# One leaky of three tiles on VectorE and four pairs on ScalarE in the head loop of a graph-attention kernel

**Trace summary.** The page is one execution under the profiler, slowest core; times in us unless marked ns, Lnnn a source line. Parts: engine busy times, 40 slices in busy tenths (PEclk is TensorE's granted clock), DMA queues, the critical chain, the costliest instruction groups (busy, mean ns, idle before and its releaser), DMA issues.

```text
span 340.5 us, 5040 instructions
## 1 busy us (share of the span) xinstructions
PE 295.3 (87%) x2064; PEld 177.3 (52%) x2070; DVE 288.7 (85%) x337; ACT 241.5 (71%) x149; POOL 192.9 (57%) x152
## 2 busy tenths in 40 slices
PE   6985679898599899899899898998998989899980
PEld 3975549445265475464464464564564545533330
DVE  5477884879978999999999999999999944589964
ACT  3665267444996999999999999998999992320010
POOL 8921141229869589599599599599499130200021
PEclk9589999979979999999999999999999999979995
DMA  7992000002200010100200200200000000000001
GB/s 226 344 310 107 4 3 0 2 14 83 81 0 2 18 66 0 59 25 2 80 1 2 81 2 0 83 0 2 0 2 1 0 2 0 0 2 0 0 15 26
DMA packets 6364, 14.01 MB, mean 41 GB/s; under 512 B 3844, under 2 KB 3884, under 8 KB 6342
## 3 DMA queue, kind: packets, MB, share of 16 engines
q1 hardware_dynamic: 5412, 12.99, 11.3%
q0 software_dynamic: 480, 0.65, 0.7%
q10 hardware_dynamic: 450, 0.07, 0.1%
HBM read 13.24 MB, written 0.39 MB: 40 GB/s over the span
## 4 chain that ended last, share of the span: by engine, by line
DVE 52%; issue 20%; PE 14%; ACT 6%; POOL 5%; DMA 1%; SPq 0%; POOLq 0%; DVEq 0%
DVE Z L732 26%; DVE Z L820 6%; DVE Z L740 5%; PE PS L999 4%; ACT Z L442 3%; POOL Z L308 3%; POOL STAT L292 3%; DVE STAT L553 3%; PE PS L876 2%; ACT Z L453 2%; PE PS L869 1%; PE PS L861 1%; DVE CEN L557 1%; DVE SQ L561 1%; DVE NRM L584 1%
## 5 line engine op out<-in xcount | busy, mean ns | idle before, releaser
L308 POOL TENSOR_SCALAR Z<-ROW,B 128x1354 f32<-128x1354 f32 x88 | 146.8, 1679 | 41.5 <-PE PS L999 33.6
L732 DVE COPY_PREDICATED Z<-AT,PS 128x1354 f32<-128x1354 uint16 x88 | 141.9, 1695 | 6.2 <-PE PS L986 4.8
L999 PE MATMUL PS<-Z,XG 128*64 128x384 f32 (+2 forms) x704 | 136.2, 466 | 4.4 <-issue 2.7
L453 ACT ACTIVATE Z<-Z,NEGC 128x4062 f32<-128x4062 f32 (+2 forms) x40 | 110.3, 2778 | 7.5 <-DVE Z L740 6.7
L986 PE MATMUL PS<-TERMS,LHS 128*64 128x512 bf16 (+1 forms) x528 | 85.3, 361 | 15.3 <-DVE Z L732 15.2
L999 PEld LDWEIGHTS PS<-Z,XG 128*64 128x64 f32 (+1 forms) x704 | 65.0, 138 | 38.5 <-issue 22.4
L442 ACT ACTIVATE Z<-Z 128x4062 f32<-128x4062 f32 (+1 forms) x24 | 77.0, 3208 | 3.0 <-DVE Z L732 3.0
L986 PEld LDWEIGHTS PS<-TERMS,LHS 128*64 128x64 bf16 x528 | 36.4, 110 | 53.2 <-DVE Z L732 33.3
L292 POOL TENSOR_TENSOR STAT<-STAT 128x4 f32<-128x4 f32 (+1 forms) x12 | 11.6, 966 | 92.2 <-DVE STAT L565 92.2
L740 DVE SCALAR_TENSOR_TENSOR Z<-Z 128x2708 f32<-128x2708 f32 (+1 forms) x16 | 48.1, 3007 | 0.0
L1128 PE MATMUL PS<-Z,WH 128*65 128x512 f32 (+3 forms) x66 | 27.2, 570 | 0.3 <-DVE Z L820 0.3
(11 more groups left out here) (178 smaller groups left out, 227.1 us busy)
## 6 DMA issues: line engine op xcount, KB each, us to landing
Z<-in_adj_dram SPq DMA_DIRECT2D x10, 677.0 KB, 9.3
ROW<-a_rows_dram SPq DMA_DIRECT2D x7, 677.0 KB, 3.7
Z<-in_adj_dram SPq DMA_DIRECT2D x1, 391.4 KB
X<-in_x_dram SPq DMA_DIRECT2D x1, 320.0 KB
out_dram<-Y SPq DMA_DIRECT2D x2, 128.0 KB
ROW<-in_L_gnn_Qw_dram POOLq DMA_DIRECT2D x1, 128.0 KB, 5.8
ROW<-in_L_gnn_Kw_dram POOLq DMA_DIRECT2D x1, 128.0 KB, 6.3
ROW<-in_L_gnn_Vw_dram POOLq DMA_DIRECT2D x1, 128.0 KB, 7.1
```

The source lines that it names most:

```text
L308: nc.gpsimd.tensor_scalar(Z[:, t, 0:N], ROW0[h % 2][:, :], 1.0, B0[:, t, h:h + 1], ALU.mult, ALU.add).then_inc(z0_ready, 1)
L453: nc.scalar.activation(Z[:, lo:hi, 0:N], Z[:, lo:hi, 0:N], ACT.Exp, bias=NEGC[:, h:h + 1]).then_inc(p_ready, 1)
L732: nc.vector.copy_predicated(Z[:, t, 0:N], AT[:, t, 0:N].bitcast(U16), U[g % 2]).then_inc(z_ready, 1)
L999: ins = mm(out_ap, XG[0:k, t, :], lower(t, 6 * n + part, 6 * n + part + 2 * tiles - 1), start=first, stop=last)
```

**Timings so far.**

| | before |
|---|---|
| median of 2 runs | 343.11 us (342.13 to 344.08) |
| profiled execution, and its span | 342.52 us, 340.5 us |
| TensorE matmul busy | 295.3 us (87%) |
| VectorE busy | 288.7 us (85%) |
| ScalarE busy | 241.5 us (71%) |
| GpSimd busy | 192.9 us (57%) |
| picks (L732) | 88 instructions, 141.9 us |
| weighing (L999) | 704 matmuls for 88 tiles, 136.2 us |
| leaky on VectorE (L740) | 16 instructions, 48.1 us |
| ScalarE's prelu (L442) and exp (L453) | 24 and 40 instructions, 77.0 and 110.3 us |

**Computes.**

```python
def _L2_gnn_ref(atom_embeddings, edges, Qw, Qb, Kw, Kb, Vw, Vb, a, Pw, Pb):
    ...
    Q = atom_embeddings @ Qw + Qb
    K = atom_embeddings @ Kw + Kb
    V = atom_embeddings @ Vw + Vb
    S1 = jnp.einsum('id,kdh->ikh', Q, A1)
    S2 = jnp.einsum('jd,kdh->jkh', K, A2)
    kidx = jnp.clip(edges, 0, nb - 1)
    e = S1[rows[:, None], kidx] + S2[rows[None, :], kidx]
    valid = (edges >= 0)[..., None]
    e = jnp.where(valid, jax.nn.leaky_relu(e, negative_slope=NEG_SLOPE), 0.0)
    attn = jax.nn.softmax(e, axis=1)
    Vh = V.reshape(n, h, d)
    out = jnp.einsum('ijh,jhd->ihd', attn, Vh).reshape(n, h * d)
    return out @ Pw + Pb
...
x = _layernorm(x + _L2_gnn_ref(x, adj, ...), axis=-1)
```

**Patch.** The runs of tiles become (0,2), (2,4), (4,6), (6,8), (8,11): ScalarE does the leaky of the first eight tiles as four pairs, VectorE that of the last three in one instruction, and the exp follows the same runs. The orders of the four queues are woven anew: GpSimd writes tiles 6 to 9 of a head one turn earlier, VectorE picks tiles 5 and 6 one turn earlier, ScalarE does two exps of the head before at the start of a turn, TensorE's turn starts with the last product of a head, and the projecting back moves from behind the third weighing to in front of it. With that, the PSUM buffer for the projected sums is the other one, and the waits on it move by one tile.

```diff
--- before.py
+++ after.py
@@ -45,9 +45,9 @@
 NORM_STEPS = 8
 SKEW = (0, 6, 9)
 SKEW1 = 6
-RUNS = [(0, 3), (3, 6), (6, 8), (8, 10), (10, 11)]
-ON_DVE = (3, 4)
-ON_ACT = (0, 1, 2)
+RUNS = [(0, 2), (2, 4), (4, 6), (6, 8), (8, 11)]
+ON_DVE = (4,)
+ON_ACT = (0, 1, 2, 3)
 RUN_OF = [n for n, (lo, hi) in enumerate(RUNS) for t in range(lo, hi)]
 W0 = 3 * D + 1
 W2 = D + 1
@@ -159,7 +159,7 @@
 
         def back_banks(h):
 
-            first = 3 * (((h + 2) * T + 1 + 1) % 2)
+            first = 3 * (((h + 2) * T + 1) % 2)
             return PS[:, first:first + 2, 0:6 * W2]
 
         def group_bank(bank, n, width):
@@ -342,17 +342,18 @@
 
             pool.wait_ge(b0_sb, 1)
             for h in range(H + 1):
-                for t in range(6, 11):
-                    z0(h - 1, t)
+                z0(h - 1, 10)
                 if h == 1:
                     residual()
-                for t in range(3):
-                    z0(h, t)
+                z0(h, 0)
+                z0(h, 1)
                 added(h - 2)
-                for t in range(3, 6):
+                for t in range(2, 6):
                     z0(h, t)
                 if h == 0:
                     features_copy()
+                for t in range(6, 10):
+                    z0(h, t)
             for n in range(2 * len(GROUPS), 4 * len(GROUPS)):
                 rstd(n)
 
@@ -475,19 +476,19 @@
             act.wait_ge(guard_max, 1)
             nc.scalar.activation(NEGC[:, :], G2[:, :], ACT.Prelu, scale=-0.2, alpha=5.0).then_inc(guard_set, 1)
             for h in range(H + 1):
+                exp(h - 1, 3)
                 exp(h - 1, 4)
                 prelu(h, 0)
                 if h == 0:
+                    proj_copy()
                     act.wait_ge(guard_set, 1)
                 exp(h, 0)
+                prelu(h, 1)
                 sums_copy(h - 1)
-                prelu(h, 1)
-                if h == 0:
-                    proj_copy()
+                prelu(h, 2)
                 exp(h, 1)
-                prelu(h, 2)
+                prelu(h, 3)
                 exp(h, 2)
-                exp(h, 3)
             for n in range(2):
                 act.wait_ge(acc_mm, n + 1)
                 nc.scalar.activation(NUM2[:, n * 3 * P:(n + 1) * 3 * P], PS[:, 6 + n, 0:3 * P], ACT.Copy).then_inc(acc_sb, 1)
@@ -760,16 +761,15 @@
                 nc.vector.memset(PS[D:P, 7, 2 * P:3 * P], 1.0).then_inc(den_ones, 1)
 
             for h in range(H + 1):
-                for t in range(5, 11):
+                for t in range(7, 11):
                     pick(h - 1, t)
-                leaky(h - 1, 3)
                 scaled_sums(h - 2)
+                leaky(h - 1, 4)
                 pick(h, 0)
                 pick(h, 1)
                 if h == 0:
                     guards_found()
-                leaky(h - 1, 4)
-                for t in range(2, 5):
+                for t in range(2, 7):
                     pick(h, t)
 
             def output_step(k, n):
@@ -977,7 +977,7 @@
                 g = h * T + t
                 if g >= 2:
                     pe.wait_ge(z_ready, g - 1)
-                if h >= 2 and t == 1:
+                if h >= 2 and t == 0:
                     pe.wait_ge(num_scaled, h - 1)
                 if g == B1_FIRST // P:
                     pe.wait_ge(b1_in[1], 3 * 16)
@@ -1020,7 +1020,7 @@
                 if not 0 <= h < H - 1:
                     return
                 pe.wait_ge(acc_sb, h + 1)
-                pe.wait_ge(z_ready, (h + 2) * T + 0)
+                pe.wait_ge(z_ready, (h + 2) * T - 1)
                 for b in range(6):
                     ins = mm(back_banks(h)[:, b // 3, b % 3 * 2 * W2:(b % 3 + 1) * 2 * W2], NUM2[:, b * P:(b + 1) * P],
                              PROJ[:, h, :], start=True, stop=True)
@@ -1028,7 +1028,7 @@
 
             def between(h):
 
-                if h == 1:
+                if h == 0:
                     idle_work(7, 8, 384, 512)
 
             def projections():
@@ -1055,36 +1055,36 @@
             u1(0, 3)
             projections()
             pe.wait_ge(den_ones, 1)
-            for h in range(1, H + 2):
-                weigh(h - 2, 8)
+            for h in range(H + 1):
+                if h > 0:
+                    u1(h - 1, 10)
+                    sums_back(h - 2)
+                    weigh(h - 1, 2)
+                    u1(h, 0)
+                    weigh(h - 1, 3)
+                    u1(h, 1)
+                    weigh(h - 1, 4)
+                    weigh(h - 1, 5)
+                    weigh(h - 1, 6)
+                    u1(h, 2)
+                    weigh(h - 1, 7)
+                    u1(h, 3)
+                weigh(h - 1, 8)
                 between(h)
-                u1(h - 1, 4)
+                u1(h, 4)
                 between(h)
-                u1(h - 1, 5)
-                weigh(h - 2, 9)
+                u1(h, 5)
+                weigh(h - 1, 9)
                 between(h)
-                u1(h - 1, 6)
+                u1(h, 6)
+                weigh(h - 1, 10)
                 between(h)
-                u1(h - 1, 7)
-                weigh(h - 2, 10)
+                u1(h, 7)
                 between(h)
-                u1(h - 1, 8)
-                between(h)
-                u1(h - 1, 9)
-                weigh(h - 1, 0)
-                u1(h - 1, 10)
-                weigh(h - 1, 1)
-                u1(h, 0)
-                weigh(h - 1, 2)
-                sums_back(h - 2)
-                weigh(h - 1, 3)
-                weigh(h - 1, 4)
-                u1(h, 1)
-                weigh(h - 1, 5)
-                u1(h, 2)
-                weigh(h - 1, 6)
-                weigh(h - 1, 7)
-                u1(h, 3)
+                u1(h, 8)
+                weigh(h, 0)
+                u1(h, 9)
+                weigh(h, 1)
 
             pe.wait_ge(p_ready, len(RUNS) * H)
             for n in range(2):
```

**Effect.** Change in run time: -3.2%.

The change makes the kernel faster: 332.85 us (median of 11 runs, 331.17 to 333.86) against 343.55 us for the kernel before (10 runs), ratio 0.9684 with a 95% interval of 0.9651 to 0.9717. The forecast was 337.0 us with a range of 334.0 to 341.0; the direction was right, the gain of 10.7 us is three quarters larger than the 6.1 us that was forecast. The profiled execution took 331.34 us, with a span of 329.3 us.

A forecast was written before the change was run, and what follows sets the result against it. ScalarE's 24.2 us was taken to bound a head; -3.7 us (loop), -4.7 (first head) and +1.6 (tail) sum to -6.8, or 336.3 us. Small waits make it 337.0 us, 8 times in 10 between 334.0 and 341.0.

The forecast's parts named there:

- its bound on the loop: Head loop: ScalarE's 24.2 us bounds a head after the change, gaining 0.6 us a head, 3.7 us over six.
- VectorE as the bound before: Head loop of the kernel before: VectorE, showing no idle, sets the pace at 24.82 us a head.
- The size of the merged leaky: VectorE's three-tile leaky: 5.1 to 5.5 us in place of 6.35 for two, freeing 0.85 to 1.25 us.
- ScalarE's floor: ScalarE's own work per head: about 24.0 us before, plus some 0.2 us for a ninth activation, 24.2 us.
- ScalarE as the bound after: Head loop after the change: ScalarE at 24.2 us, no longer VectorE, limits a head.
- The first head: Start: ScalarE runs through without its waits, so the second head's first prelu starts near 104.3 us, 4.7 us earlier.
- The tail: End: three tiles wait for the last exp, about 1.3 us more; last head's ScalarE work 0.3 us longer.
- The feared reverse: TensorE's three weighings before the third product: VectorE waits 1.2 us per head, loop 26 us, time near 348 us.

**Why the prediction was wrong in size.**

The forecast had the direction and the instruction that pays. The step that failed is its bound on the loop: ScalarE's 24.2 us a head, which left 0.6 us a head to gain, where a head measured 23.6 us and the gain 1.2 us.

**The main cause.** VectorE set the time of a head before, and the one leaky of three tiles takes 4.38 us where the two took 6.35. A head fell from 24.82 to 23.62 us, 7.2 us over six heads. With the single leaky split in two again and nothing else changed, the two took 5.81 us, a head 24.66 us, and the kernel 339.67 in place of 332.85 us. So in the new order of the queues the merge is worth about 6.8 of the 10.7 us. The second head, which starts 4.65 us earlier, makes the rest, less 1.0 us that the end gives back. It pays only with VectorE's scaled sums ahead of it: with the leaky put ahead of them in the new kernel the time was 374.66 us, and with the merge alone in the old queues, where the leaky stood ahead too, it was 346.46 us against 343 us.

**VectorE as the bound before: right.** The forecast read from a head of 24.82 us without idle on VectorE that this engine set the pace. The runs agree: 1.4 us more leaky per head brought 1.0 us per head back.

**The size of the merged leaky: wrong.** The forecast took the one-tile leaky's 2.71 us, against 1.56 us alone, as mostly sharing with GpSimd that would be paid once more, and gave the merged one 5.1 to 5.5 us. It measured 4.38 us. The sharing was 1.15 of the 2.71 us, less than half. In the last head of the kernel before, when GpSimd had no more z0 to do, VectorE's timeline shows what both instructions take alone:

```profile
270.49 2.97 DVE L740 SCALAR_TENSOR_TENSOR Z<-Z 128x2708 f32<-128x2708 f32 x1
...
274.51 1.56 DVE L740 SCALAR_TENSOR_TENSOR Z<-Z 128x1354 f32<-128x1354 f32 x1
```

That is 4.53 us together, so 4.38 us is a leaky of three tiles with nothing in its way. The extra time was the rest of a GpSimd instruction already under way when the leaky came, so it depends on what GpSimd does at that moment. In the new order the leaky follows the sums for which GpSimd waits, and the cost moved to GpSimd's add to Y, 1.54 us before and 5.63 us after. There was just slack enough for it: the first z0 behind the add ends 0.3 us before the pick that needs it starts. With the merge in the old place, where a GpSimd instruction was under way, the same leaky took 4.92 us. The Trainium skill, page SBUF — State Buffer, section Who interferes with whom, says that a VectorE instruction with two SBUF inputs contends with a GpSimd instruction that reads SBUF, that the port pair they share is an exclusive lock, and that "issue order, not op shape, decides who blocks". The trace agrees with that rule: the add, which started 0.16 us behind the leaky, ends 1.4 us after it.

**ScalarE's floor: wrong, and the largest miss.** The forecast took ScalarE's work before as 24.82 less 0.80 us of idle, added 0.2 us for a ninth activation, and let 24.2 us and small waits of 0.1 us bound the head, a loop gain of 3.7 us, 3.1 with the waits. Measured was a ScalarE head of 23.6 us without idle, and a loop gain of 7.2 us. Taking the idle off did not give ScalarE's own work: in the last head before, whose exps wait for nothing, it took 281.84 - 257.95 = 23.89 us to the end of the last exp, and a next prelu would have started some 0.1 us ahead of that end, as ScalarE's instructions that wait for nothing do here: 23.8 us, not 24.0. Nor did an instruction more make a head longer: the last head after took 269.80 - 246.06 = 23.74 us, 0.15 us less. ScalarE's timeline of the last head before has these prelu and exp instructions:

```profile
261.57 3.68 ACT L453 ACTIVATE Z<-Z,NEGC 128x4062 f32<-128x4062 f32 x1
...
265.85 3.58 ACT L442 ACTIVATE Z<-Z 128x4062 f32<-128x4062 f32 x1
269.46 3.69 ACT L453 ACTIVATE Z<-Z,NEGC 128x4062 f32<-128x4062 f32 x1
273.06 2.44 ACT L442 ACTIVATE Z<-Z 128x2708 f32<-128x2708 f32 x1
```

In the last head the prelu instructions took, from start to start, 3.62 + 3.61 + 2.47 = 9.70 us as three runs and 2.47 + 3 x 2.35 = 9.52 us as four. A prelu of a pair is 2.44 us long, but takes only 2.35 us where the next instruction works on another run, and 2.47 us where the exp of the same tiles follows and has to wait for its end. Before, each prelu was followed by its own exp; after, one of four is. The Trainium skill, page ScalarE: Activation LUTs, section What ACT_TABLE_LOAD costs, gives 186 ns plus 0.833 ns an element for an instruction with immediate scale and bias, and says that ScalarE's instructions back to back overlap by about 93 ns. The trace agrees: 2.44 us for 2708 elements, and 0.09 us from 2.44 to 2.35.

**ScalarE as the bound after: wrong.** With 0.5 us of exp taken off ScalarE, by leaving out 200 of 1354 columns of three tiles, a head stayed at 23.68 us, and with the leaky of these columns left out on VectorE as well, 0.62 us, at 23.66 us. Then both waited for TensorE, VectorE 0.39 us ahead of its third pick and ScalarE 0.49 us ahead of its copy of the sums, and the chain of waits ran through the weighing (42%) and the picks (27%). So ScalarE's queue (23.60 us) and a ring through TensorE and the picks (23.66 us) come out within 0.1 us of each other. VectorE's queue alone would be shorter: its leaky lost 1.97 us, a head only 1.14 (24.82 to 23.68, from leaky to leaky), and most of the rest went into waits for TensorE. That these 1.14 us lie in the 0.85 to 1.25 us that the forecast gave VectorE is therefore luck. That ScalarE showed no idle came from a backlog: in the second head its exp of tiles 8 to 10 started 0.6 us after the leaky's end, and it worked this off at 23.60 us a head until, in the last head, it started right at it (266.11 against 266.08 us). Which wait in TensorE's ring would have to go first was not tried.

**The first head: right.** Forecast were 4.7 us from an earlier first prelu and from the projections being copied before TensorE needs them; the second head started 4.65 us earlier (104.36 us), the first prelu itself at 79.77 in place of 81.17 us. With runs of three on ScalarE in the new order this first prelu came at 81.02 us, so the pairs bring it forward. The gain does not hang on the merge: with the leaky split it started at 104.26 us.

**The tail: right in kind, a little too dear.** Three tiles of weighing behind the last exp were to cost 1.3 us, and a longer last head 0.3 us. The wait behind the last exp grew from 2.37 to 3.55 us, by 1.2 us, ScalarE's last head was not longer, and 1.02 us was given back in all.

**The feared reverse** was that three weighings in a row ahead of the third product would leave VectorE waiting for TensorE by 1.2 us a head. It came at about half that size. In the new kernel the three run from 217.00 to 220.71 us, beside the leaky (214.34 to 218.72 us) and the two picks behind it, and the third pick follows without a wait. But the fourth and fifth pick come 1.75 and 1.86 us behind the one ahead in place of 1.60, and the scaled sums wait 0.17 us for TensorE: some 0.6 us a head, which the 1.97 us saved in the leaky covered.

**What to carry to other kernels.**

Where VectorE and GpSimd get into each other's way, look in the timeline at what GpSimd has under way when the VectorE instruction starts; one placed right behind a result that GpSimd waits for paid nothing here (4.38 us), and one instruction left no gap for GpSimd to come in between, as two did (5.81 us). Before taking an engine's floor as its busy time plus a fixed cost per instruction, read the distances from start to start, by what follows: an instruction that doesn't wait for the one ahead hid part of its cost here (2.35 against 2.47 us). And an engine without idle need not be the bound: shortening its work by half a microsecond told more than its full row.

**What the runs showed of the hardware.**

TensorE's clock fell behind a standstill. With the leaky ahead of the scaled sums, TensorE stood still for 4.15 us in every head; by stretch, this run shows (busy us of each engine, then the granted clock, DMA share, GB/s):

```profile
196.00:211.00 15.00, 14.12 (x107) 8.21 (x105) 14.65 (x10) 11.67 (x6) 9.07 (x7) 1.00 0.12 46
211.00:216.20 5.20, 1.13 (x8) 0.29 (x4) 5.10 (x3) 5.20 (x4) 0.00 (x0) 0.92 0.00 0
216.20:222.00 5.80, 5.72 (x25) 3.56 (x27) 2.32 (x2) 3.44 (x1) 4.34 (x3) 0.50 0.01 3
222.00:227.00 5.00, 5.00 (x36) 2.93 (x34) 1.71 (x2) 3.86 (x2) 3.78 (x3) 0.98 0.00 0
```

The granted clock was 1.00 ahead of the standstill, 0.50 for the 5.8 us behind it, and 0.98 after that; weighing one tile took 2.77 us there in place of 1.45. The clock of 0.50 is the lower of the two levels, 1.2 GHz, and 1.00 is 2.4 GHz. The Trainium skill, page TensorE: Matmul & The Clock Gate, section What's actually happening, names these levels for an idle and a busy array; the rows agree. So a wait that looks like 4 us on TensorE cost a head 7 us here (30.7 against 23.7 us): 4.15 us of standstill and, as an estimate, half of the 5.8 us at the lower clock.
